# Two selective-scan and mixture-of-experts layers: rows gathered per block, float32 second product, rows of C read back from DRAM

## The diff under test

The dispatch goes. The normalised rows are stored once to DRAM in float32; the list of rows of each block is found by inverting the slots (one-hot comparisons on VectorE and GpSimd, matmuls that sum them in 8 chunks), and each block is gathered by one indirect DMA on GpSimd's queue, six blocks ahead. Rows are transposed in float32, two blocks at a time, and split after that. The hidden tile is no longer split: the second product runs in float32 with float32 w2 and float32 bias. The rows of C go to DRAM in the preparation and are read back, one DMA to all partitions for each state, through a ring of four. The exponentials come in four lots of four a group, each followed by a table load for Gelu. Blocks start in scan group 1, after its sixth state (7, 10, then 11 a group, six ticks of drain after the scan), and in the second layer run nine to a group in all eight. A product of the heads reads its second operand in another order. The core of the diff:

```diff
...
-FIRST = 2
-BPG = BLOCKS // (GROUPS - FIRST)
-ROWF = 2 * D + 2
-DRAIN = 5
+TICKS = ((0, 7, 10, 11, 11, 11, 11, 11), (9,) * GROUPS)
+LATE = 6
+WINDOW = 4
+CR = 4
+BPG = 9
+DRAIN = 6
 BACK = 4
 HR = 3
-DISP = 4
 XIN = 4
-XR = 6
-assert BLOCKS >= 2 * TILES + NE - 1 and BPG % XR == 0 and BPG + DRAIN - 1 <= NS
+XR = 8
+RR = 4
+AHEAD = 6
...
-                e.dma_start(slots_dram[l].rearrange("(b p) c -> p b c", p=P),
-                            fill[:, :].unsqueeze(1).to_broadcast([P, BLOCKS, ROWF])).then_inc(s_zeroed[l], 16)
...
+                for g in range(GROUPS):
+                    if l == 0:
+                        e.wait_ge(s_xn, g + 1)
+                    else:
+                        e.wait_ge(s_gb, g + 1)
+                    e.dma_start(rows_dram[l][g * GC:(g + 1) * GC, :].rearrange("(t p) c -> p t c", p=P),
+                                (xf if l else xn)[:, g * TG:(g + 1) * TG, :]).then_inc(s_rout, 16)
+                    if l == 0:
+                        e.wait_ge(s_cT, g + 1)
+                        e.dma_start(c_dram[:, group(g)], c_stage[112:128, g % 2, :]).then_inc(s_cst[g % 2], 16)
                 if l == 0:
+                    for k in range(2):
+                        e.wait_ge(s_cst[k], 16 * GROUPS // 2)
+                    for g in range(GROUPS):
+                        for n in range(NS):
+                            at = g * NS + n
+                            if at >= CR:
+                                e.wait_ge(s_prod, at - CR + 1)
+                            e.dma_start(c_ring[:, at % CR, :], c_dram[n:n + 1, group(g)].to_broadcast([P, GC]))\
+                                .then_inc(s_c[at % CR], 16)
+                for r in range(RR):
...
-                for k in range(2):
-                    for i in range(DISP):
-                        if k == 1:
-                            e.wait_ge(s_disp[l][i], 16 * part)
-                            st.seq(e.iota(rows_id[:, i * part:(i + 1) * part], pattern=[[P, part]],
-                                          base=NTOK + i * part * P, channel_multiplier=1))
-                        for t in range(i * part, (i + 1) * part):
-                            e.indirect_dma_start(slots_dram[l], bass.IndirectOffsetOnAxis(slot[:, k, t:t + 1], 0),
-                                                 rows[:, t, :], None).then_inc(s_disp[l][i], 16)
-                for g in range(FIRST, GROUPS):
-                    for j in range(BPG):
-                        e.wait_ge(s_res, blockno(l, g, j) + 2)
-                        hold()
-                        e.indirect_dma_start(res_dram[l], bass.IndirectOffsetOnAxis(ids_of(j % XR), 0),
-                                             res[:, j % XR, :], None, bounds_check=NRES - 1,
-                                             oob_is_err=False).then_inc(s_sent[j % XR], 16)
+                for c in POOL_HIGH if l else range(CHUNKS):
...
+                def fetch(b):
+                    at = l * BLOCKS + b
+                    if at >= XR:
+                        e.wait_ge(s_xr, (at - XR) // 2 + 1)
+                    e.indirect_dma_start(xrow[:, b % XR, :], None, rows_dram[l],
+                                         bass.IndirectOffsetOnAxis(row_of[:, b:b + 1], 0)).then_inc(s_row[b % XR], 16)
+                def send(b):
+                    e.wait_ge(s_res, l * BLOCKS + b + 1)
+                    e.indirect_dma_start(res_dram[l], bass.IndirectOffsetOnAxis(pair_of[:, b:b + 1], 0),
+                                         res[:, b % RR, :], None, bounds_check=NRES - 1,
+                                         oob_is_err=False).then_inc(s_sent[b % RR], 16)
+                for b in range(AHEAD):
+                    fetch(b)
+                for b in range(BLOCKS):
+                    if b + AHEAD < BLOCKS:
+                        fetch(b + AHEAD)
+                    send(b)
...
+                e.copy(xrT[:, pair % 2, 0, :], channels(l)).then_inc(s_xrout, 1)
...
-                e.copy(hid_h[:, j % HR, :], hid[:, j % 2, :]).then_inc(s_hh, 1)
...
+            def scan_group(g, expert, due):
+                for n in range(NS):
+                    if (tick := tick_at(g, n)) is not None:
+                        blocks_tick(0, tick, expert)
+                    if n % WINDOW == 0 and 0 < g * NS + n <= (GROUPS - 1) * NS:
+                        due.extend(range(g * NS + n - WINDOW, g * NS + n))
+                    if due and (tick is None or tick % 2 == 0):
+                        for at in due:
+                            decay_of(at // NS + 1, at % NS)
+                        due.clear()
+                        if g > 0:
+                            table_for(ACT.Gelu)
...
-            def c_row(g, n):
-                if n >= 2:
-                    e.wait_ge(s_prod, g * NS + (n - 1))
-                spread(g, n, 2 + n % 2, s_cb, NS)
...
-                    ins = e.transpose(px[:, k * D:(k + 1) * D], xrow[:, j % XR, k * D:(k + 1) * D], idh[:, :])
...
+                for k in range(2):
+                    ins = e.transpose(channels(l)[:, k * D:(k + 1) * D], xrow[:, (b + k) % XR, :], idf[:, :])
                 ins.then_inc(s_xr, 1)
-            block_expert = {}
...
-                both, high = po[:, 0:2 * D], po[:, 0:D]
-                e.matmul(both, ones_h[:, :], b2_parts[:, bass.ds(en * (2 * D), 2 * D)], start=True, stop=False)
+            def block_down(l, b, expert):
+                at = l * BLOCKS + b
+                en = expert(b)
+                e.wait_ge(s_gelu, at + 1)
+                if at >= 2:
+                    e.wait_ge(s_res, at - 1 + l)
...
-                    at = en * (2 * HID) + (l * NE * 2 * HID + c * 2 * D)
-                    hh, hl = hid_h[:, j % HR, c * P:(c + 1) * P], hid_l[:, j % 2, c * P:(c + 1) * P]
-                    e.matmul(high, hl, w2_all[:, bass.ds(at, D)], start=False, stop=False)
-                    ins = e.matmul(both, hh, w2_all[:, bass.ds(at, 2 * D)], start=False, stop=(c == HC - 1))
+                    w = bass.ds(en * HID + (l * NE * HID + c * D), D)
+                    ins = e.matmul(outcome(l, b), hid[:, b % HR, c * P:(c + 1) * P], w2[:, w],
+                                   start=False, stop=(c == HC - 1))
...
+            def invert(l, c):
+                e.wait_ge(s_low1, l * CHUNKS + c + 1)
+                for i in range(CHUNK):
+                    e.matmul(po[:, 0:BLOCKS], low_one[:, c % 2, i, :], high_one[:, c % 2, i, :],
+                             start=(c == 0 and i == 0), stop=False)
+                    ins = e.matmul(po[:, 0:BLOCKS], low_one[:, c % 2, i, :], high_row[:, c % 2, i, :],
+                                   start=False, stop=(c == CHUNKS - 1 and i == CHUNK - 1))
+                ins.then_inc(s_inv, 1)
...
+            def head_group(g, expert):
+                for i, tick in enumerate(ticks_of(1, g)):
+                    blocks_tick(1, tick, expert)
                     if i == 1:
                         head_products(g)
-                    if i >= BPG - 4:
-                        head_sum(g, i - (BPG - 4))
-            for g in range(0, FIRST):
-                head_group(g, with_blocks=False)
-            e.wait_ge(s_b2p, 2)
-            head_group(FIRST, wrap=False)
-            for g in range(FIRST + 1, GROUPS):
-                head_group(g)
-            for i in range(BPG, BPG + DRAIN):
-                blocks_at(1, GROUPS - 1, i)
...
+            def lows(l, c):
+                if c >= 2:
+                    e.wait_ge(s_inv, l * CHUNKS + c - 1)
+                for i in range(CHUNK):
+                    q = c * CHUNK + i
+                    e.tensor_scalar(low_one[:, c % 2, i, :], count_h[:, :], at_f[:, 0, q:q + 1], None,
+                                    ALU.is_equal)
+                if l == 0 or c in POOL_HIGH:
+                    e.wait_ge(s_high1, POOL_HIGH.index(c) + CHUNKS + 1 if l else c + 1)
+                else:
+                    st.seq(highs(e, c))
+                e.tensor_scalar(high_row[:, c % 2, :, :].rearrange("p i c -> p (i c)"),
+                                high_one[:, c % 2, :, :].rearrange("p i c -> p (i c)"), 0.0, row_f[:, 0:1],
+                                ALU.is_gt, ALU.mult).then_inc(s_low1, 1)
+            def rows_at(l):
+                e.wait_ge(s_inv, (l + 1) * CHUNKS)
+                v = po[:, 0:BLOCKS]
+                st.seq(e.tensor_scalar(empty, v, 0.0, float(NRES + P), ALU.is_equal, ALU.mult))
+                st.seq(e.scalar_tensor_tensor(out=pair_of[:, :], in0=v, scalar=float(-P), in1=empty,
+                                              op0=ALU.add, op1=ALU.add))
+                e.tensor_scalar(row_of[:, :], pair_of[:, :], NTOK - 1, None, ALU.bitwise_and).then_inc(s_idx, 1)
...
+                for c in range(CHUNKS if l else 0):
+                    lows(l, c)
...
-            def block_split(l, g, j):
-                e.wait_ge(s_hh, blockno(l, g, j) + 1)
```

(200 more changed lines are left out.)

375 lines of the change are left out of this document (154 added, 221 removed).

## The program it belongs to

```python
# layer 0
xn = layernorm(x)
B, C = xn @ W_bc                       # 16 states each
delta = softplus(xn @ W_dt @ W_dtproj + b_dtproj)
h[t] = exp(delta * A) * h[t-1] + delta * xn * B      # for each of 16 states, along a sequence
y = sum over states of C * h  + D_param * xn
x = x + y + moe(xn)
# layer 1
xn = layernorm(x)
Q, K, V = xn @ W_Q.T, xn @ W_K.T, xn @ W_V.T          # 16 heads of 8, all per token
tran = softmax(K over heads) . V ;  att = softmax(Q) . tran
xn2 = layernorm(xn) * gamma + beta
x = x + att + xn + moe(xn2)
# moe: top_w, top_i = top_k(softmax(logits), 2)
#      out = sum over the 2 experts of top_w * (gelu(x @ w1 + b1) @ w2 + b2)
```

## Baseline

| | before |
|---|---|
| median of 3 runs | 1079.96 us (1077.5 to 1082.0) |
| profiled execution, its own time | 1075.82 us |
| its span | 1074.1 us |
| TensorE busy, matmuls | 695.7 us, 65% |
| VectorE busy | 841.2 us, 78% |
| ScalarE busy | 528.1 us, 49% |
| GpSimd busy | 384.7 us, 36% |
| mean granted TensorE clock | 0.781 of full speed |
| preparation and routing, layer 0 | 0 to 122 us |
| scan groups 0 and 1, without blocks | 122 to 232 us |
| scan groups 2 to 7, twelve blocks each | 232 to about 552 us |
| results added, norms and routing, layer 1 | 552 to 654 us |
| head groups 0 and 1, without blocks | 654 to about 742 us |
| head groups 2 to 7 and the last block | 742 to about 1050 us |
| results added, output | 1050 to 1074 us |

### Its profile

One profiled execution on the slowest core, in us unless ns is written; L12 is line 12 of the kernel. 1 busy time (PEld: TensorE's weight loads), 2 busy tenths in 40 slices (PEclk: granted clock), 3 DMA queues, 4 the chain that ended last, 5 costly groups with the idle time before them and its releaser, 6 DMA issues.

```text
span 1074.1 us, 17046 instructions
## 1 busy us (share of the span) xinstructions
PE 695.7 (65%) x4452; PEld 434.3 (40%) x4452; DVE 841.2 (78%) x1702; ACT 528.1 (49%) x1217; POOL 384.7 (36%) x358
## 2 busy tenths in 40 slices
PE   1874365369898989898940462432696877869670
PEld 0331121135464645454520351321475665647450
DVE  4898997399999999999968666622867769495968
ACT  2567532045767686767611721001665656565630
POOL 1565477502121313131310565774232232333320
PEclk9656597599898989998975555665796978788785
DMA  7259911101010101010132000111011111111108
GB/s 241 88 128 167 151 48 50 54 1 37 23 36 25 37 23 34 26 37 23 34 109 61 1 0 33 47 47 47 23 32 31 35 33 31 32 32 37 31 19 235
DMA packets 80124, 58.47 MB, mean 54 GB/s; under 512 B 9922, under 2 KB 71816, under 8 KB 80036
## 3 DMA queue, kind: packets, MB, share of 16 engines
q1 hardware_dynamic: 67108, 38.42, 16.6%
q0 software_dynamic: 8704, 16.87, 5.0%
q10 hardware_dynamic: 4224, 2.10, 0.7%
HBM read 28.89 MB, written 29.50 MB: 54 GB/s over the span
## 4 chain that ended last, share of the span: by engine, by line
DVE 31%; issue 25%; PE 22%; ACT 9%; DMA 7%; another core or an unknown queue 2%; SPq 1%; ACTq 0%; DVEq 0%; POOLq 0%
DVE work L1082 6%; ACT decay L521 4%; PE pb L827 4%; DVE decay L1231 4%; DMA results<-res,xrow 4%; PE py L709 3%; DVE hid_l L1045 3%; DVE work L1224 3%; DMA xrow<-slots 3%; DVE x L970 2%; PE po L749 2%; DVE work L1091 2%; PE ph L732 2%; PE pb L690 2%
## 5 line engine op out<-in xcount | busy, mean ns | idle before, releaser
L431 POOL DMA_INDIRECT results<-res,xrow x144 | 164.2, 1140 | 484.8 <-DVE res L1050 471.0
L1082 DVE TENSOR_TENSOR_SCAN work<-decay,work 128x256 f32<-128x256 f32 x256 | 162.2, 675 | 1.1
L425 POOL DMA_INDIRECT slots<-rows,slot x128 | 135.3, 1057 | 72.3 <-issue 36.8
L533 ACT ACTIVATE hid<-ph,b 128x128 f32<-128x128 f32 x432 | 123.2, 368 | 73.4 <-PE ph L734 60.6
L709 PE MATMUL py<-work,idf 128*128 128x512 f32 x256 | 142.5, 645 | 1.1 <-DVE work L1091 1.0
L690 PE MATMUL pb<-parts,pick 96*128 96x512 bf16 x256 | 85.9, 417 | 58.9 <-DVE work L1091 31.2
L749 PE MATMUL po<-w,hid_h 128*128 x576 | 123.9, 295 | 0.0
L525 ACT COPY xrT<-px 128x256 f16<-128x256 f16 x144 | 53.3, 370 | 135.9 <-PE px L717 135.6
L521 ACT ACTIVATE decay<-big,avec 128x512 f32<-128x512 f32 x128 | 82.5, 711 | 76.3 <-DVE work L1082 42.1
L748 PE MATMUL po<-w,hid_l 128*128 x576 | 115.3, 234 | 0.0
L1045 DVE TENSOR_TENSOR hid_l<-hid,hid_h 128x512 f16<-128x512 f32 x144 | 98.4, 683 | 18.2 <-ACT hid_h L539 17.9
(11 more groups left out here) (189 smaller groups left out, 1429.5 us busy)
## 6 DMA issues: line engine op xcount, KB each, us to landing
slots<-xrow SPq DMA_DIRECT2D x2, 4644.0 KB, 32.3
xrow<-slots SPq DMA_DIRECT2D x144, 64.5 KB
decay<-in_w SPq DMA_DIRECT2D x32, 256.0 KB, 3.3
decay<-results SPq DMA_DIRECT2D x16, 256.0 KB, 3.7
big<-results SPq DMA_DIRECT2D x16, 256.0 KB, 4.8
results<-res,xrow POOLq DMA_INDIRECT x144, 2.3
x<-in_x SPq DMA_DIRECT2D x4, 512.0 KB, 6.2
slots<-rows,slot POOLq DMA_INDIRECT x128
```

Of the source, the lines that this page charges most:

```text
L425: e.indirect_dma_start(slots_dram[l], bass.IndirectOffsetOnAxis(slot[:, k, t:t + 1], 0), rows[:, t, :], None).then_inc(s_disp[l][i], 16)
L431: e.indirect_dma_start(res_dram[l], bass.IndirectOffsetOnAxis(ids_of(j % XR), 0), res[:, j % XR, :], None, bounds_check=NRES - 1, oob_is_e ...
L533: ins = e.activation(hid[:, j % 2, c * P:(c + 1) * P], hidden(l, j)[:, c * P:(c + 1) * P], ACT.Gelu, bias=b1[:, col(en * HC + (l * NE * HC ...
L1082: ins = e.tensor_tensor_scan(work[:, 2 + n % 2, sl], decay[:, n, sl], work[:, n % 2, sl], 0.0, ALU.mult, ALU.add)
```

## Timing with the edit

The edit cost 10.3% of the run time.

| | before | after |
|---|---|---|
| median of ten runs each | 1078.18 us (1075.33 to 1085.70) | 1192.35 us (1183.65 to 1194.54) |
| ratio | | 1.103, 95% interval 1.100 to 1.107 |
| profiled execution, span | 1074.1 us | 1190.9 us |
| mean granted TensorE clock | 0.781 | 0.760 |

The prediction was 990 us, between 950 and 1,045. This is the busy time of each engine on the page of the kernel after, with its share of the span.

What follows compares the result with a forecast made beforehand. TensorE was expected to bind the scan groups at 48 us each. Savings of 43 us in the first layer and 55 in the second, 98 in all, gave 982 us, raised to 990 for unseen waits; range 950 to 1,045.

Steps and rivals of the forecast that it cites:

- two kinds of groups that would become shorter: Loops over eight groups: six scan groups at 48 us, saving 30 us, and eight second-layer groups at 38 us, before 49.
- The step that failed: Scan groups: TensorE's load stays near 46 us despite float32 and binds at 48 us a group; 30 us saved over six.
- the 8 us that it added for waits not seen: Whole kernel: the sum gave 982 us, and the prediction leaned to 990 for waits not seen.
- The rival named in the prediction: TensorE far longer with float32, or lower clock: groups 60 us in scan, 47 in second layer, about 1,125; slower given 0.05.
- Scan groups 0 and 1: First two scan groups: without dispatch, with 15 us of comparisons, 97 us instead of 110; 13 saved.
- VectorE's block work: Scan: half a 256-wide subtraction and one copy, 0.45 us a block; VectorE needs 43 us a group with 11 blocks.
- The drain and the inversion: The drain after the scan costs 12 us; the inversion adds 25 us ahead of the second layer's groups.
- Preparation: Preparation in both layers becomes lighter and brings 12 us.
- Second-layer groups: Eight groups of nine blocks at 38 us, before 49, with a contiguous product, then 12 us of drain; layer saves 55.

## Afterwards

### Why the prediction was wrong

It said 990 us, from two kinds of groups that would become shorter; the kernel took 1192 and became 10% slower.

**The main cause.** Each block's rows are fetched by an indirect DMA on GpSimd's queue, and the same queue sends the results. The program issues fetch(b + 6) and then send(b), which waits for the result of block b. So the fetch of the second block of a pair stands behind the result of the block seven earlier, which VectorE writes only one tick (one block's step in the program, 4.6 us where no rows are waited for) before TensorE is to transpose the pair. Every hop then lies on TensorE's path: 1.0 us and 0.3 for the send, 1.0 for the fetch, 1.5 to 3.1 from its end to the transposes. In the changed kernel TensorE sat idle before the transposes for 76 us in the first layer and 48 in the second, and, its queue being in order, VectorE stood behind it (131 us before the weighing by C). With the fetches eight blocks ahead instead of six, and nothing else changed, the ratio to the kernel before went from 1.103 to 0.958 (0.952 to 0.965); with seven it was 0.962.

**How some 70 us of idle became 130.** With the fetches eight blocks ahead, scan groups 2 to 7 and their drain take 318.5 us instead of 448.6. TensorE's idle time in this stage falls from 99 to 28 us, 68 of the 71 before the transposes, and its busy time for the same instructions from 349 us at a mean clock of 0.82 to 290 at 0.96: 71 and 59 us make the 130. No run changes the clock alone. That the gaps lower it is read from a stretch right behind one of them, where the granted clock was 0.50, and from both going together.

**The step that failed** was "I expect its load to stay near 46 us and to bind, at 48 us a group", said of TensorE in the scan groups. As a sum of work it was nearly right: with the fetches eight blocks ahead a scan group takes 50.4 us and TensorE is busy for 47.3. It left out when the rows arrive, and with six ahead a group took 71.9 us. The diff showed it: the loop of fetch(b + AHEAD) and send(b) on one queue, AHEAD of 6 and a result written five ticks after the block's turn. The prediction never set those two numbers side by side, and the 8 us that it added for waits not seen were worked out from nothing. With the rows in time the ratio of 0.958 would be 1,033 us (an estimate, on the 1078 us of the kernel before): inside the range, but still 43 us above the 990, through the smaller misses below.

**The rival named in the prediction**, TensorE too slow through float32 or a lower clock, at 1,125 us, had the right direction and an effect in place of the cause. The clock did fall, behind the gaps. With the second product in one bfloat16 pass instead of float32 and the fetches still six ahead, the kernel still took 1.066 times the time before, so float32 isn't the main cause.

**Scan groups 0 and 1**: 97 us forecast, 102.8 measured, 96.9 with eight ahead. The forecast started from 110 us, up to the first blocks' work at 232; from VectorE's first instruction of group 0 to that of group 2 the kernel before took 104.5, so 2 us were saved (8 with eight ahead) and not 13. The second group became shorter (65 us to 51), but group 0 grew from 39 to 51 us, with VectorE busy for 38.7 us before and 50.8 after: the comparisons of the inversion stand there.

**VectorE's block work**: estimated at 0.45 us a block, it is 0.28 for the copy and half of 0.40 for the subtraction, 0.48. VectorE's load of a scan group, 43 forecast, is 44.4. Nearly right.

**The drain and the inversion**: 12 us more forecast after the scan, 11.4 measured (last scan to first addition 12.5 before, 23.9 after); 25 us forecast for the inversion ahead of the second layer's blocks, 25.2 measured. Right.

**Preparation**: 12 us saved in both layers forecast, 7 in the first and none in the second measured. Mis-sized.

**Second-layer groups**: 38 us forecast; 46.2 measured, 40.6 with eight ahead. The contiguous product did take 1.22 us instead of 2.01. Groups and drain were to take 316 us and took 383.5; 40 of the missing 67 are the same wait for rows (343.2 with eight ahead). Of the rest, 2.6 us a group are 21; TensorE is busy there for 36.4 of 41 us at a clock of 0.83, a load for which the prediction gave no number in this layer. With the second product in one bfloat16 pass as well, a group takes 37.6 us.

### What to carry to other kernels

A prefetch distance counts only from the event that releases the prefetch. Where fetches and result sends share an in-order queue, write down behind which send each fetch stands and at which tick that send's data is ready, and compare it with the tick that uses the fetched rows; here six blocks on paper were one tick in time, and one block more took the ratio to the kernel before from 1.103 to 0.962. A wait on TensorE's path is also to be priced twice, once as idle time and once as the slower clock seen behind it (here 71 and 59 us).

### What the runs showed of the hardware

- An indirect DMA of 128 rows of 512 bytes holds GpSimd's queue for 1.03 us (gather) or 1.04 (send) on average, with 0.30 us between two that don't wait. Transposes that waited for their rows began 1.5 us after the end of the gather at the earliest, and up to 3.1 us in the scan, where 256 KB reads of the rows of C ran at the same time. With all but the first four of those reads left out, 20 of 24 such waits in the scan ended 1.5 to 1.7 us after the gather, the others up to 2.7.
- The edge was sharper than I had expected: from fetches six blocks ahead to seven the ratio moved by 0.141, from seven to eight by 0.004, within the noise.
- In the kernel before, scan group 1 took 65 us where group 0 took 39, with TensorE idle for 3 to 8 us at a time while the dispatch ran; behind these waits stand waits of VectorE whose releasers the profile mostly doesn't name. In the changed kernel, which has no dispatch, group 1 takes 51 us. What it was isn't settled; nothing was run on it.
